# Differential attention with a mixture of experts: next head's keys loaded an iteration later, and all tiles joined in one way

**Profiler page.** How to read it: one execution, slowest core, us unless ns; L and a number is a source line. 1 busy time by engine, 2 the same in 40 slices (tenths; PEclk the granted TensorE clock), 3 DMA queues, 4 the chain that set the end, 5 groups by cost and what they waited for, 6 DMA issues and landing times. The chain is left out here.

```text
span 4867.1 us, 112307 instructions
## 1 busy us (share of the span) xinstructions
PE 4475.5 (92%) x32592; PEld 3379.5 (69%) x32592; DVE 3444.2 (71%) x7046; ACT 3295.0 (68%) x4730; POOL 2623.9 (54%) x3291
## 2 busy tenths in 40 slices
PE   8999799899989999999889989998998999999998
PEld 6888566666666666666666666666667999997767
DVE  4444499999999999999999999999994222231115
ACT  3333499999999999999999999999993111121111
POOL 2222477777777777777777777877780000000110
PEclk9999899999999999999999999999999999998999
DMA  8665677877787778777877787778764100104977
GB/s 279 204 204 190 160 154 155 167 153 152 157 168 148 151 151 165 152 153 156 165 153 155 156 165 154 154 157 169 146 140 111 39 34 30 39 28 160 283 211 285
DMA packets 523055, 748.38 MB, mean 154 GB/s; under 512 B 133363, under 2 KB 341235, under 8 KB 520960
## 3 DMA queue, kind: packets, MB, share of 16 engines
q0 software_dynamic: 89984, 356.88, 37.5%
q1 hardware_dynamic: 411904, 365.73, 27.1%
q10 hardware_dynamic: 21120, 25.17, 1.5%
HBM read 281.50 MB, written 160.71 MB: 91 GB/s over the span
## 5 line engine op out<-in xcount | busy, mean ns | idle before, releaser
L728 ACT ACTIVATE attend_p<-attend_p,attend_nmax 128x2048 f32<-128x2048 f32 x1024 | 2062.8, 2014 | 135.5 <-DVE attend_p L762 135.1
L657 PE MATMUL attend_p_t<-attend_ident,attend_p 128*128 128x128 f32 x8192 | 1380.9, 281 | 211.9 <-ACT attend_aT L719 181.2
L637 PE MATMUL attend_p_s<-attend_k,attend_q 128*128 (+1 forms) x4096 | 1468.1, 440 | 26.8 <-DMA attend_q<-qd 20.3
L657 PEld LDWEIGHTS attend_p_t<-attend_ident,attend_p 128*128 128x128 f32 x8192 | 965.6, 141 | 758.4 <-ACT attend_aT L719 368.8
L762 DVE TENSOR_SCALAR_CACHE_REDUCE attend_p<-attend_p_s,attend_low 128x1024 f32<-128x1024 f32 x1024 | 1309.8, 1279 | 68.7 <-PE attend_p_s L637 55.1
L762 DVE TENSOR_SCALAR_CACHE_REDUCE attend_p<-attend_p_s 128x1024 f32<-128x1024 f32 x1024 | 1243.2, 1214 | 40.4 <-PE attend_p_s L637 39.6
L719 ACT ACTIVATE attend_aT<-attend_p_t 128x512 f32<-128x512 f32 x1536 | 866.6, 596 | 109.5 <-PE attend_p_t L657 107.0
L837 POOL TENSOR_TENSOR attend_p<-attend_p 128x512 f32<-128x512 f32 x512 | 806.5, 1575 | 0.0
L831 POOL TENSOR_SCALAR attend_p<-attend_p,attend_coef 128x1536 f32<-128x1536 f32 (+1 forms) x512 | 685.7, 1339 | 107.5 <-POOL attend_coef L826 107.5
L637 PEld LDWEIGHTS attend_p_s<-attend_k,attend_q 128*128 128x128 f32 x4096 | 628.5, 194 | 47.2 <-issue 34.2
L671 PE MATMUL attend_p_o<-attend_aT,attend_v 128*32 128x256 f32 x8192 | 554.4, 388 | 74.2 <-DMA attend_v<-vd 73.2
(11 more groups left out here) (169 smaller groups left out, 6689.4 us busy)
## 6 DMA issues: line engine op xcount, KB each, us to landing
attend_p<-attend_p POOLq DMA_DIRECT2D x256, 768.0 KB, 6.0
attend_p<-attend_p POOLq DMA_DIRECT2D x256, 512.0 KB, 4.8
attend_k<-kd SPq DMA_DIRECT2D x256, 256.0 KB, 5.8
attend_q<-qd SPq DMA_DIRECT2D x2048, 32.0 KB, 4.0
qd<-project_both SPq DMA_DIRECT2D x64, 512.0 KB, 2.8
kd<-project_both SPq DMA_DIRECT2D x64, 512.0 KB, 2.8
experts_ewg<-in_wge SPq DMA_DIRECT2D x32, 704.0 KB, 6.2
experts_ewu<-in_wue SPq DMA_DIRECT2D x32, 704.0 KB, 7.6
```

Source lines behind the costliest of these rows:

```text
L637: last = pe.matmul(p_s[n % 2][:, c * 512:(c + 1) * 512], q[t][:, n // 2, :], k[:, bass.ds((i // BPB) % 2, 1), n // 2, at:at + 512].rearran ...
L657: last = pe.matmul(p_t[n % 2][:, c, :], p[t][0][:, at:at + P], ident[:, :], start=True, stop=not twice, is_transpose=True)
L728: act.activation(p[t][m][:, :], p[t][m][:, :], ACT.Exp, bias=nmax[:, t, m:m + 1], scale=-1.0, accum_out=sums[:, t, m:m + 1]).then_inc(expd, 1)
```

**Starting point.**

| what | value |
|---|---|
| median of 3 runs | 4868.65 us (4863.91 to 4871.13) |
| profiled execution, its own time | 4868.68 us |
| its span in the profile | 4867.1 us |
| TensorE (PE) busy | 4475.5 us, 92% |
| VectorE (DVE) busy | 3444.2 us, 71% |
| ScalarE (ACT) busy | 3295.0 us, 68% |
| GpSimd (POOL) busy | 2623.9 us, 54% |
| software DMA queue (mostly the accumulating transfers) | 356.88 MB, 37.5% of 16 engines' span |
| first hardware DMA queue | 365.73 MB, 27.1% |

**Task.**

```python
# B, S, D = 2, 2048, 512; 16 heads of 32, so 32 (batch, head) pairs
attn1 = softmax(einsum('bhqd,bhkd->bhqk', q1, k1) / sqrt(32))
attn2 = softmax(einsum('bhqd,bhkd->bhqk', q2, k2) / sqrt(32))
out = einsum('bhqk,bhkd->bhqd', attn1 - lam * attn2, v)
out = out.transpose(0, 2, 1, 3).reshape(B, S, D) @ o_w.T
x = x + out + moe(layernorm(x))
```

**Modification.** The tuple `DOUBLE` becomes empty: in every tile the accumulating DMA joins columns 512 to 2047, GpSimd scales 1536 columns first and then 512, and TensorE transposes each group once. TensorE waits for the accumulating transfer ahead of group 1 in all tiles, where tiles 1 and 3 waited ahead of group 2. The next head's keys are loaded behind the queries of the third iteration instead of the second; the values stay in the second. The inner loops over iterations are written out.

```diff
-DOUBLE = (1, 3)
+DOUBLE = ()
...
             loads(0, 0, v_head=0)
-            loads(0, 1, next_head=1)
-            for c in range(2, BPB):
-                loads(0, c)
+            loads(0, 1)
+            loads(0, 2, next_head=1)
+            loads(0, 3)
             with sp.Fori(1, HEADS - 1) as g:
                 loads(g, 0)
-                loads(g, 1, next_head=g + 1, v_head=g)
-                with sp.Fori(2, BPB) as c:
-                    loads(g, c)
+                loads(g, 1, v_head=g)
+                loads(g, 2, next_head=g + 1)
+                loads(g, 3)
             loads(HEADS - 1, 0)
             loads(HEADS - 1, 1, v_head=HEADS - 1)
-            for c in range(2, BPB):
-                loads(HEADS - 1, c)
+            loads(HEADS - 1, 2)
+            loads(HEADS - 1, 3)
```

**Estimate beforehand.** The prediction took VectorE and ScalarE to bound attention's steady stretches. From 4868.7 us it subtracted 29 (transposes), 77 (values' wait) and 16 (stretch after) and added 80 (larger transfers): 4827, stated as 4830 us, range 4775 to 4895 us.

**After the run.** Run time went down by 1.1%.

The median went from 4869.9 to 4817.7 us: the ratio is 0.9891, with a 95% interval of 0.9847 to 0.9935. That is 52 us less, and the forecast of 4830 us was 39 us less.

A forecast was written before the change was run, and what follows sets the result against it.

The forecast's parts named there:

- TensorE's wait for the values would go: In attention, moving the keys frees the values' transfer; the 70.5 us in 29 waits should go: 2.4 us per head, 77 us.
- The stretch behind that wait would mend: The stretch after the values' wait, at a granted clock of 0.86, should mend by some 0.5 us per head, 16 us.
- Removing the doubled transposes: In steady attention, four fewer transposes per pair of tiles save 0.15 us for six undisturbed pairs per head, 29 us in all.
- the right bound: In attention's steady stretches VectorE and ScalarE are the bound, working 11.65 and 11.78 of 12 us; TensorE works 11.37.
- The larger transfers would cost 80 us: 256 KB more per pair do not fit in the keys' iteration: 2.5 us of new TensorE waits per head, 80 us.
- The steady DMA share: In steady attention stretches, the added transfers raise the DMA share from 0.70 to near 0.82, which still fits.
- The forecast's way to a slower kernel: Surplus transfers stay queued behind the keys, each tile waiting about 0.3 us more: 150 us back, some 4900 us; slower 0.27.

**Why the forecast came out right in sum and wrong in one of its steps.**

**The main cause.** The gain comes from the values no longer being loaded behind the next head's keys, which now go out an iteration later. It is halved by the larger accumulating transfers, which meet the keys. With the keys alone moved the kernel took 4760.5 us (ratio 0.9768), with the joining alone changed 4966.6 us (ratio 1.0199), and with both 4817.7 us. So moving the keys gives 108 us, and the new joining takes 57 us of them back (98 us where keys and values share an iteration).

**TensorE's wait for the values would go, 77 us: right.** It was 70.5 us in 29 waits and does not occur any more; the values land in 3.8 us instead of 6.3. Most of their trouble was their place behind the keys. The kernel before with nothing altered but the values' issue moved ahead of the last 512 KB of keys took 4771.4 us in its one run, with 13.5 us of that wait left; the values were issued 0.9 us sooner there and landed in 4.9 us. The Trainium skill, in "DMA: Bandwidth & Descriptors", section "Queues, rings and completion order", says that each DMA engine takes the descriptors of one queue in the order of its ring, and turns in round-robin between queues. The landing of 6.3 us behind the keys and 4.9 us ahead of the last of them agrees with the first part.

**The stretch behind that wait would mend, 16 us: right in kind.** The wait was followed by TensorE at half clock (1.2 instead of 2.4 GHz). The timeline of the kernel before shows it: after 2.42 us of idle, sixteen value matmuls take 1.93 us, against 1.07 us at full clock 8.5 us later. The granted clock of these two places (the number ahead of the last two) is 0.50 and 1.00.

```profile
1553.87 1.93 PE L671 MATMUL attend_p_o<-attend_aT,attend_v 128*32 128x256 f32 x16 [2.42 <-DMA attend_v<-vd]
...
1562.35 1.07 PE L671 MATMUL attend_p_o<-attend_aT,attend_v 128*32 128x256 f32 x16
```

```profile
1554.00:1556.00 2.00, 2.00 (x17) 0.73 (x17) 0.00 (x0) 0.00 (x0) 2.00 (x4) 0.50 0.89 183
...
1562.00:1564.00 2.00, 2.00 (x23) 1.06 (x22) 2.00 (x5) 1.07 (x3) 0.38 (x2) 1.00 0.16 33
```

By the granted clock of the traces, TensorE spent 68 us at half clock between 600 and 3600 us in the kernel before (16 stretches), 27 us in the kernel after (8) and 150 us with the joining alone changed (30). Within 700 to 3500 us there was none with the keys alone moved, and none with only the values issued ahead of the last keys. Heads of the kernel before that hold no such stretch took 96.2 us, those with 3.4 us of it 97.7 and those with 6.8 us 99.0. The waits for the values were the same in all three kinds, 2.42, 2.46 and 2.46 us a head, so the wait itself does not explain the longer ones. Over 30 heads (14, 12 and 4 of each kind) that is 29 us, where the forecast had 16. No run held the clock by itself, so this share of the gain is read from which heads were longer, not shown apart. Together with the wait it was forecast at 93 us, and the keys alone moved gave 108. The Trainium skill, in "TensorE: Matmul & The Clock Gate", Part 1, names these two levels of TensorE's clock, 1.2 and 2.4 GHz. The traces agree: the same sixteen matmuls take 1.8 times as long at a granted clock of 0.50 (1.93 against 1.07 us).

**Removing the doubled transposes would give 29 us: wrong.** This is the step that failed. The forecast was that four transposes fewer in every pair of tiles would shorten each of six pairs per head by 0.15 us. The four transposes do leave TensorE 0.44 us per pair of tiles, but the tiles do not come any faster. An undisturbed iteration of four tiles took 23.13 us before and 23.12 us after. With the keys moved, the transfers kept small and the doubled transposes left out (TensorE then waits for the transfer one group sooner), the kernel took 4757.4 us, against 4760.5 with the transposes, which is no difference that can be measured. In a steady window VectorE and ScalarE worked 11.65 and 11.78 of 12 us before and 11.77 and 11.76 after; TensorE only went from 11.37 to 11.05. The forecast had found the right bound, and then counted half of these engines' last tenths of idle time as gain for work taken off an engine that was not the bound. It had also read the window's busy time of 11.65 us as the time of a pair; by the additions a pair takes 11.56 us.

**The larger transfers would cost 80 us, where they meet the keys: right in place, too large by 23 us.** TensorE's waits for the accumulating transfer went from 23.9 to 100.8 us, 77 us more, close to the 80 of the forecast. The price in time is less than the waits, the 57 us between the keys alone moved and both. That it is the meeting with the keys is shown by the full change with the keys of two heads loaded once and all later key transfers left out, in one run of 4734.5 us: 5.3 us of these waits remain, and the third iteration of a head falls from 25.4 to 23.2 us. That it is the bytes and not the wait one group sooner is shown by the kernel with the keys moved, the sooner wait and small transfers, in which tiles 1 and 3 leave out a part of the joining: 22.6 us of waits, 4757 us.

The steady DMA share was forecast at 0.82 and is 0.78. The forecast took 1.4 us of all 16 engines for the 256 KB more per pair; by the software queue's share, 37.5% of 4867 us before and 43.6% of 4839 after, it was 1.1 us. The forecast's way to a slower kernel was that the surplus stays queued into the tiles behind the keys. It did not last: the third iteration took 25.40 us, but the fourth 23.12, as before. So that way was not taken.

The errors partly cancel: 29 us of gain too much at the transposes, 15 us too little at the values and the clock, 23 us of cost too much at the transfers. The sum of 4827 us is 9 us from the measured 4818, closer than its steps deserve; that closeness is luck. The measured interval of the ratio, 0.985 to 0.994, alone is about 40 us wide.

**What to carry to other kernels.**

A change of two parts can gain by one and lose by the other: here the better half alone was worth twice the whole. Work taken off an engine that is not the bound was worth nothing here, even with that engine over 90% busy. The bytes given in exchange were free in the stretches at a DMA share of 0.78, and cost time behind those where it passed 1. A small transfer that is needed soon is worth trying ahead of bulk loads that are needed late: in this kernel that swap alone gave 97 us.

**What the runs showed of the hardware that was not expected.**

A short wait of TensorE can cost more than itself, as far as the lengths of the heads tell. In the kernel before, with a wait of about 2.4 us for the values in each head, between none and 6.8 us at half clock came with it, and heads with 6.8 us took 2.8 us longer than heads with none. What decides between them stays open. Shorter waits came with it too: in the kernel after, whose values come in time, all eight stretches at half clock stand at a wait of 1.5 to 1.8 us for the accumulating transfer. With the joining alone changed, where waits for the accumulating transfer (105 us) came on top of those for the values (78 us), each of the 30 heads compared had such a stretch, of 3.4 us in 16 of them and of 6.8 us in 14.

Accumulating transfers of 20% more bytes (1,536 instead of 1,280 KB per pair) raised the keys' landing from 5.8 to 7.3 us and the values' from 6.3 to 8.2 us where all met in one iteration, though they are on another queue. The accumulating transfers of 768 KB themselves still landed in a median of 6.0 us. With the keys an iteration later the same bytes raised the keys' landing only from 5.6 to 5.9 us.
